# The end of the talking-heads block: its filler products taken out, its last two groups chosen on VectorE, its last copies shared

## What was changed

- TensorE no longer runs the 16 products of `keep_warm`.
- For the last two groups (62 and 63) `choose` and `weights` run on VectorE behind its last search, with a reciprocal in place of the power, instead of on GpSimd; new semaphores carry them.
- Of each of the last unit's two output copies (two halves, each of two sets of 64 partitions) ScalarE does the lower partitions and VectorE the upper.
- The last unit's projection goes to a bank of its own, and its first four products wait only for the first half of the outputs, the other four for the second.

```diff
-    WARM_TAIL = (0, 0, 4, 4, 4, 4, 0, 0, 0, 0, 0)
-    WARM_N = 256
+    CLOSING = NGROUP - 2
...
+        def projected(q):
+
+            return ps_x[:] if q < NUNIT - 1 else ps_c[:, 1, :]
...
                 for g in range(0, NGROUP, 2):
-                    for part in (bias, clear, choose, weights):
+                    for part in (bias, clear, choose, weights) if g < CLOSING else (bias, clear):
                         part(g)
                         part(g + 1)
...
-                    pe.wait_ge(post_ready, g + 1)
+                    if g < CLOSING:
+                        pe.wait_ge(post_ready, g + 1)
+                    else:
+                        pe.wait_ge(last_post, g - CLOSING + 1)
...
                 def project(q):
 
-                    pe.wait_ge(oT_ready, 4 * (q + 1))
-                    out = ps_x[64 * (unit(q) % 2):64 * (unit(q) % 2) + 64, 0:D]
+                    if q < NUNIT - 1:
+                        pe.wait_ge(oT_ready, 4 * (q + 1))
+                    out = projected(q)[64 * (unit(q) % 2):64 * (unit(q) % 2) + 64, 0:D]
                     for j in range(NJ):
+                        if q == NUNIT - 1 and j % 4 == 0:
+                            pe.wait_ge(oT_ready, 4 * q + j // 4 + 1)
+                            pe.wait_ge(last_oT, j // 4 + 1)
...
-                def keep_warm(count):
-
-                    for _ in range(count):
-                        pe.matmul(ps_m[:, 0, 0:WARM_N], ident, st.w[:, 0:WARM_N], start=True, stop=True)
-
...
-                    if n >= NGROUP:
-                        keep_warm(WARM_TAIL[n - NGROUP])
...
-                    act.wait_ge(chosen, g + 1)
+                    if g < CLOSING:
+                        act.wait_ge(chosen, g + 1)
+                    else:
+                        act.wait_ge(last_chosen, g - CLOSING + 1)
+                        act.wait_ge(nb_ready, g + 1)
...
-                    for par in range(2):
+                    for par in range(2) if q < NUNIT - 1 else range(1):
...
+                def choose(g):
+
+                    w = width(g)
+                    kth_score = top[:, g % 4, ROUNDS - 1, 7:8]
+                    dve.wait_ge(step[g % 2], mark(g, MARKS[g][-1]))
+                    dve.wait_ge(exped, g - 2)
+                    kept_scores = Dk[:, g % 3, 0:w]
+                    chain.done(dve.tensor_scalar(kept_scores, Dt[:, g % NDT, 0:w], kth_score, -BIG, ALU.is_lt, ALU.mult))
+                    chain.wait()
+                    dve.tensor_tensor(kept_scores, Dt[:, g % NDT, 0:w], kept_scores, ALU.add).then_inc(last_chosen, 1)
+
+                def weights(g):
+
+                    dve.wait_ge(exped, g + 1)
+                    inverse = rden[:, g % 4:g % 4 + 1]
+                    chain.done(dve.reciprocal(inverse, den[:, g % 4:g % 4 + 1]))
+                    chain.wait()
+                    dve.wait_ge(back, back_before(g - 3))
+                    dve.tensor_scalar(post[:, g % 4, :], st.piece("post"), inverse, None, ALU.mult).then_inc(last_post, 1)
+
+                def keep_last_outputs(half):
+
+                    dve.wait_ge(weighted, 2 * (NUNIT - 1) + half + 1)
+                    if half == 0:
+                        dve.wait_ge(out_made, NUNIT - 1)
+                    o = (ps_o, ps_x)[half][:].rearrange("p (j a s) -> p j a s", j=4, a=2)
+                    dve.tensor_copy(OT[64:P, 4 * half:4 * half + 4, :], o[64:P, :, 1, :]).then_inc(last_oT, 1)
+
+                for part in (choose, weights):
+                    part(CLOSING)
+                    part(CLOSING + 1)
                 residual(NUNIT - 2)
+                for half in range(2):
+                    keep_last_outputs(half)
                 residual(NUNIT - 1)
```

More of the change, by code:

```diff
@@ L1913, in talking_attention @@
         pool_done = st.sem("pool_done")
+        last_chosen, last_post, last_oT = (st.sem(n) for n in ("last_chosen", "last_post", "last_oT"))
         weighted, oT_ready, out_made, added, q_made, q_kept = (st.sem(n) for n in (
@@ L2385, in residual @@
                     dve.wait_ge(out_made, q + 1)
-                    dve.tensor_tensor(x, ps_x[rows, 0:D], x, ALU.add).then_inc(added, 1)
+                    dve.tensor_tensor(x, projected(q)[rows, 0:D], x, ALU.add).then_inc(added, 1)
                     if q in LAST:
```

## What the kernel has to compute

```python
def _L2_attn_ref(x, Wq, Wk, Wv, pre_proj, post_proj, mem_k, mem_v, Wout, bout):
    q, k, v = heads of x @ Wq.T, x @ Wk.T, x @ Wv.T      # k, v get 64 memory rows ahead
    dots = jnp.einsum('bhid,bhjd->bhij', q, k) * SCALE
    dots = jnp.einsum('bhij,hk->bkij', dots, pre_proj)
    dots = jnp.where(causal[None, None], mask_value, dots)
    kth = jax.lax.top_k(dots, TOPK)[0][..., -1:]
    dots = jnp.where(dots < kth, mask_value, dots)
    attn = jax.nn.softmax(dots, axis=-1)
    attn = jnp.einsum('bhij,hk->bkij', attn, post_proj)
    out = jnp.einsum('bhij,bhjd->bhid', attn, v)
    return out @ Wout.T + bout                            # heads laid side by side
```

## The kernel as it stood

| what | value |
|---|---|
| time, median of 3 (lowest, highest) | 1070.05 us (1069.7, 1076.15) |
| the profiled execution: its time, its span | 1074.08 us, 1072.3 us |
| PE, DVE, ACT, POOL busy | 81%, 65%, 39%, 30% of the span |
| last search for the largest (MAX8) begins | 798.63 us |
| choice, exponentials and weights of groups 62 and 63 | 799.02 to 803.46 us |
| projection of the last unit but one (q = 6) begins | 800.71 us |
| residual of the last unit begins | 814.78 us |
| TensorE's first product of the next sublayer | 818.55 us |
| a TENSOR_SCALAR of 128x128 f32 on DVE (L212), on POOL (L2107, with the scores) | 0.34 us, 0.71 us |
| granted clock on 785 to 797.3 us, on 800.2 to 814.8 us, on 818.5 to 822 us | 0.50, 1.00, 0.50 |

### One profiled run, no edit

How to read it: one execution, slowest core, us unless ns; L and a number is a source line. 1 busy time by engine, 2 the same in 40 slices (tenths; PEclk the granted TensorE clock), 3 DMA queues, 4 the chain that set the end, 5 groups by cost and what they waited for, 6 DMA issues and landing times. The chain is left out here.

```text
span 1072.3 us, 15700 instructions; the slowest of 8 cores (1066.7 to 1072.3 us)
## 1 busy us (share of the span) xinstructions
PE 869.9 (81%) x4936; PEld 683.3 (64%) x4936; DVE 698.8 (65%) x2528; ACT 413.0 (39%) x997; POOL 316.6 (30%) x514
## 2 busy tenths in 40 slices
PE   6896869669989887788686785867898899889867
PEld 3564748356869766566575574756776768666557
DVE  4644635555631349999999999999983521454344
ACT  3551323323334355354343333334432244453233
POOL 1000041320011205464535445556670021200022
PEclk9896969878989899798899797888668869889878
DMA  4003000204030000000000000000003020000210
GB/s 115 1 1 114 6 21 1 80 1 158 1 113 2 11 1 1 1 1 1 1 1 1 1 1 1 1 1 2 2 2 133 28 89 1 10 1 1 83 50 7
DMA packets 2820, 27.97 MB, mean 26 GB/s; under 512 B 561, under 2 KB 817, under 8 KB 1714
## 3 DMA queue, kind: packets, MB, share of 16 engines
q1 hardware_dynamic: 2738, 26.96, 7.3%
HBM read 26.83 MB, written 0.13 MB: 25 GB/s over the span
## 5 line engine op out<-in xcount | busy, mean ns | idle before, releaser
L2421 DVE MAX8 top<-arena_even 128x8 f32<-128x192 f32 (+30 forms) x473 | 168.1, 407 | 0.0
L2426 DVE MATCH_REPLACE8 arena_even<-top,arena_even 128x264 f32<-128x264 f32 (+46 forms) x409 | 157.5, 403 | 0.0
L221 POOL TENSOR_TENSOR ln_rstd<-ln_var,consts 128x1 f32<-128x1 f32 x44 | 24.9, 567 | 394.9 <-DVE ln_var L191 392.8
L2314 ACT ACTIVATE arena_odd<-Dk,nb 128x264 f32<-128x264 f32 (+31 forms) x64 | 36.1, 565 | 136.5 <-POOL Dk L2109 136.2
L2194 PE MATMUL ps_c<-post_over,arena_odd 128*128 128x128 f32 (+1 forms) x384 | 72.2, 324 | 13.0 <-ACT ST L2033 6.1
L2173 PE MATMUL ps_m<-arena_even 128*128 128x264 f32 (+55 forms) x112 | 48.1, 517 | 39.2 <-ACT arena_even L2288 39.2
L1513 DVE SCALAR_TENSOR_TENSOR X<-ps_y,cw,X 128x128 f32<-128x128 f32 x90 | 25.7, 345 | 82.8 <-PE ps_y L1360 82.8
L2194 PEld LDWEIGHTS ps_c<-post_over,arena_odd 128*128 128x128 f32 (+1 forms) x384 | 55.9, 212 | 23.2 <-issue 10.2
L2022 PE MATMUL ps_c<-QB,KT 128*128 128x128 f32 (+1 forms) x336 | 53.2, 324 | 21.2 <-ACT AT L2334 20.4
L2107 POOL TENSOR_SCALAR Dk<-Dt,kth 128x520 f32<-128x520 f32 (+24 forms) x25 | 49.4, 1974 | 65.8 <-DVE kth L2437 65.8
L2022 PEld LDWEIGHTS ps_c<-QB,KT 128*128 128x128 f32 (+1 forms) x336 | 49.1, 226 | 21.9 <-issue 21.9
(11 more groups left out here) (422 smaller groups left out, 2175.4 us busy)
## 6 DMA issues: line engine op xcount, KB each, us to landing
arena_even<-w_dram SPq DMA_DIRECT2D x1, 4180.0 KB, 16.1
arena_odd<-w_dram SPq DMA_DIRECT2D x1, 4100.0 KB, 15.3
arena_odd<-w_dram SPq DMA_DIRECT2D x1, 3460.0 KB, 14.7
arena_even<-w_dram SPq DMA_DIRECT2D x1, 3076.0 KB, 12.3
arena_even<-w_dram SPq DMA_DIRECT2D x1, 2944.0 KB, 11.7
arena_odd<-w_dram SPq DMA_DIRECT2D x1, 2306.0 KB, 10.3
arena_even<-w_dram SPq DMA_DIRECT2D x1, 2057.5 KB, 9.8
arena_even<-w_dram SPq DMA_DIRECT2D x1, 1024.0 KB, 10.2
```

The lines of the kernel that those rows point to most:

```text
L2421: dve.max(eight(g, r, half), source(g, r, half)).then_inc(step[g % 2], 1)
L2426: dve.match_replace(source(g, 1, half), eight(g, r, half), source(g, r, half), -BIG).then_inc(step[g % 2], 1)
```

## Timing with the edit

The kernel now needs 0.58% less time.

| what | before | after |
|---|---|---|
| time, median (lowest, highest) of 19 runs each | 1070.59 us (1068.85, 1109.96) | 1067.26 us (1064.07, 1102.67) |
| ratio after to before, 95% interval | | 0.9942 (0.9924 to 0.9961) |
| the profiled execution: its time, its span | 1074.08, 1072.3 us | 1065.45, 1063.7 us |
| PE, DVE, ACT, POOL busy | 81%, 65%, 39%, 30% | 80%, 66%, 39%, 29% |
| talking-heads block, 8 cores | 448.3 us on cores 0 to 3, 450.0 on 4 to 7 | 445.3 us on all |

The medians hold a few executions in which one die ran at a lower clock, and the ratio leaves them out. The kernel is 0.6% faster (1 - 0.9942), about 6.2 us: a gain clear of its interval, and under 1%.

A forecast was written before the change was run, and what follows sets the result against it. TensorE's order was taken to bound the block's end; 6.6, 0.4 and 1.0 us made 8.1 together at an early clock rise. Expecting a later rise, it took minus 5.5 us as likeliest: 1064.5 us, range 1060.5 to 1070.

The forecast's parts named there:

- The mechanism: Block's end, 800 to 818 us: TensorE's order sets the time; discarded products, about 1.9 us per lot, delay the last mixing.
- What bounds the tail: 800 to 818 us: TensorE's order; last weights ready at 803.46 us, their mixing starting only at 808.69.
- The likeliest case: Block's end: clock rises near 803 us, gain 5 to 6 us; likeliest sum minus 5.5 us.
- The prediction's other case: Block's end: clock 0.50 throughout, residual starts at about 812.6 us against 814.78, a gain of 2.2 us.
- the prediction's first sum: Block's end with the clock rising at 800 us as before: 8.1 us gained together.
- its three terms, 6.6, 0.4 and 1.0: Block's end: 6.6 us from the earlier last mixing, 0.4 from the shared copy, 1.0 from overlapping half the projection.
- the sum to 802.5 us: Last mixing: weights ready on VectorE near 801.6 us, mixing ends near 802.5 instead of 809.1, 6.6 us gained.
- the shared copy: Last unit's output copies at the block's end: sharing them takes 0.4 us off.
- the overlap: Last unit's projection: overlapping half of its 1.96 us takes 1.0 us off.
- it simply moves forward: What follows the block: moves forward only, its clock having been low at the start anyway.
- The way to a slower time: Cross attention, 824 to 840 us: TensorE stays at 0.50, costing up to 9 us more, about 1077 us.

## Review

### Why the prediction was right in its sum, and where its steps were off

The prediction was 1064.5 us, 5.5 us less, and the measured gain is about 6.2 us (ratio 0.9942, interval 0.9924 to 0.9961). The main cause of it is that the 16 discarded products (four lots of four) no longer stand in TensorE's order. With them taken out and nothing else, the kernel took 0.9953 of its time before (0.9930 to 0.9977), 5.0 us less; with all the rest of the change and those products kept it took 0.9991 (0.9954 to 1.0028), no difference clear of the interval. In the block that was changed, the last three lots are the cause: taking them alone out shortened it by 4.7 us (447.3 to 442.6 us, and 449.05 to 444.3), while taking out the first lots it again by 1.0 to 2.7 us, since the clock then rises later. The mechanism was right for the block's order and wrong for its clock, and the sum came out by luck: the block gained 3.85 us in the mean and not 5.5, and the rest of the kernel, where nothing was forecast, gained some 2 us.

1. *What bounds the tail.* The prediction said that TensorE's order does, not the choice of the last groups. That held: in the kernel before, the last weights (the mixing matrix scaled for the last groups) waited from 803.46 to 808.69 us, and after, the mixing begins at 802.51 us, as soon as TensorE is through with the projection of unit 6, the last but one.
2. *The clock.* The likeliest case had the clock rise near 803 us and the block 5 to 6 us shorter. This step failed: without the first discarded lot the clock stays at 0.50 until about 809 us, and the block is shorter by 3.0 us on four cores and 4.7 on four. The prediction's other case, 0.50 throughout, was nearer on the core that it had read: it had the last residual 2.2 us earlier, and it came 2.9 us earlier (441.7 instead of 444.6 us after the block's start, core 0). On the other four cores the gain is larger because the clock had risen later there already before, at 433.0 instead of 429.6 us into the block; the prediction had read one core. Putting back that first lot alone brought the clock to 1.00 at about 797 us on core 0 and cut the time from the start of unit 6's projection to the last residual from 13.19 to 8.42 us, at a price of 2.3 us. So the low clock costs 4.8 us, which is most of what the prediction's first sum, with the clock at 1.00 from 800 us on, had too much: 8.1 us (its three terms, 6.6, 0.4 and 1.0, add up to 8.0) against 3.0.
3. *The choice on VectorE.* The prediction had the weights ready at 801.6 us, and they are at 801.36, 2.1 us earlier than before. It counted them in the sum to 802.5 us; they are worth nothing, since with choice and weights back on GpSimd the block took the same 445.2 to 445.3 us.
4. *Copies and split projection.* The prediction took 1.4 us for them (0.4 for the shared copy and 1.0 for the overlap) at clock 1.00. They don't add: the projection starts 0.87 us sooner and that is all, 0.95 us measured with the discarded products kept. At the low clock they are worth more: with the copies back on ScalarE and the projection waiting for all of them the block took 447.4 us instead of 445.3, 2.1 us more. Without that wait the clock rose 439.8 us into the block and met the projection in its middle (2.41 us); with it the clock rose 443.2 us in, at the projection's end (3.63 us).
5. *What follows the block.* The prediction said that it simply moves forward. In the profiled executions it became 2.1 us shorter in the mean, in the self-attention of core 0 with a granted clock of 0.93 against 0.89. This, not foreseen, makes up for the 1.65 us by which the block's gain of 3.85 fell short of 5.5. Over all executions that the ratios count, the mean span of the eight cores fell by 1.1 to 2.2 us more than the block in the three other kernels without the last three lots, so it isn't a matter of one execution alone; by what way an unchanged stage gains stays open.
6. *The way to a slower time.* The prediction feared 0.50 on the cross attention's products between 824 and 840 us. They ran at 1.00 after on all eight cores, and the cross attention of core 0 took 43.5 us at 0.79 against 44.7 at 0.77 before.

The Trainium skill, page "TensorE: Matmul & The Clock Gate", section "Part 1: The HAM clock gate", says that the array runs at half rate by default and that activity releases it, between 1.2 and 2.4 GHz. Both levels are in this trace, at 0.50 and 1.00. The same page, section "Why this matters for your kernels", advises to keep TensorE busy without a break to reach the full rate. The traces agree with it only in part: on core 4 after, TensorE is shown busy from 783.8 to 797.3 us without a break and the clock stays at 0.50, while with four discarded products in the place of what followed it came to 1.00.

### What to carry to other kernels

Discarded products that are to raise the clock paid here only up to the rise: of the four lots the first bought the clock, and the three behind it stood on the path, at 1.00, and cost 4.7 us together. Before work is moved off a slow engine, look at where its result is used: here it lay ready for 5.2 us, and with the filler gone the engine that used it still had other work in front. A wait just ahead of a burst of products can cost more than its own length if the clock is about to rise: here closing one of 0.87 us went with 2.1 us. And read the clock on every core before forecasting: here it rose 3.4 us later on four of the eight, and the same change was worth 3.0 us on one half and 4.7 on the other.

### What the runs showed of the hardware

- A busy TensorE isn't a TensorE at full clock: 3.30 of 3.30 us busy at 0.50 from 794.0 to 797.3 us, before and after.
- In all seven kernels the clock's rise in the block's tail came at one of a few times after the block's start: 429.6 to 429.8 or 433.0 us with the first discarded lot, 439.8 to 440.1 us without it, and 443.2 to 443.5 us without it and with 0.87 us of idle time ahead of the last projection.
- The time that the same instructions take falls into a few values, not a spread: the self-attention took 74.9, 77.4, 78.2 to 78.3 or 79.0 to 79.5 us in all kernels here. The shortest had the highest mean clock (0.93), but 79.0 us had 0.89 and 78.3 us 0.87.
